# Attention block on one core: two y tiles leave PSUM ahead of k's third block, and ScalarE scales the modulation's rows

## The chip, the core and the metric

The kernel runs on one core of a Trainium2 chip. Its time is the device time of one execution in microseconds (us), and lower is better. A core has five engines that run at the same time and meet at semaphores: TensorE (PE, matmuls into the eight banks of PSUM), VectorE (DVE), ScalarE (ACT), GpSimd (POOL) and SyncE (SP, which issues the DMA transfers here).

## The reference, cut to what matters

For each of 16 batches of 512 rows by 512 columns, with 8 heads of 64 columns:

```
xn  = layernorm(x)
q   = softmax(xn @ Wq + bq)  over each head's 64 columns
k   = softmax(xn @ Wk + bk + mask)  over the 512 rows
v   = (xn @ Wv + bv) * mask
att = k^T v          per head, 64 x 64
y   = q att
scale, shift = split(silu(emb) @ W_emb + b_emb)     one row of each per batch
hh  = layernorm(y) * ln2_w * (1 + scale) + ln2_b * (1 + scale) + shift
out = x + silu(hh) @ W_out + b_out
```

The factor and the summand that stand behind layernorm(y) are the modulation: two rows of 512 numbers per batch. The kernel calls them `mod_rows` while all 16 batches lie side by side in SBUF, 128 columns to a quarter of the lanes, and `mod_all` when the two rows of one batch have been spread over all 128 lanes.

## The kernel before, in words

A batch is four tiles of 128 rows (t = 0 to 3); k is made transposed, in four blocks of 128 columns (f = 0 to 3). Every matrix product with a weight is three float16 products of high and low halves, so a tile takes 12 matmuls of 128x512. PE's order in a batch is k, v, q, attention, the output product of the batch before, y. The code of each engine is written out by hand in order, and the semaphores alone tie the engines together. Batch i of a function is its first argument, so `y_out(0, t)` belongs to the first batch and `k_out(1, f)` to the second. The banks are used twice over: `LOW` holds k and the output product, `HIGH` holds v, then q, then y. The second batch's v product of tile t therefore waits until `y_out(0, t)` on DVE has taken y's tile t from its bank (`y_ready`).

The places that the change touches:
- `h_scaling` on DVE finds one power of two for the modulation of all batches, `h_half`, scales `mod_cols` (used only in the last batch) and the two halves of `mod_rows` with it (L1018), and then makes two small scales (L1019, L1020). SP waits for both halves (`modrow_ready`), stores `mod_rows` to device memory in four transfers (L369), waits for those (`mod_stored`), and loads the first batch's two rows back, spread over the lanes, as `mod_all` (L282).
- Behind `h_scaling`, DVE evicts the second batch's k (`k_out`, L1026, with `k_biases`, L1033 and L1035), then takes y of the first batch (`y_out`, L1129), its statistics (L1134, L1138), and goes on to `centred` (L1052), which waits for `mod_all`, `modulated` (L1059), `v_out` (L1039), `v_low` (L1044), `silu` (L1064), `q_out_max` and so on, in this order on one engine.
- `x_sums(2)` on ACT makes the third batch's sums: four passes that sum (L591), then four that sum squares (L595). The second batch's k exponentials (`k_exp`, L669) follow.
- The second batch's attention product on PE (L1535) waits for the last `v_low`; its y product waits for `attention_low` (L1117) on DVE.

Of the kernel before, what the change touches and what calls it, by code (L numbers as in the profile page):

```python
# [9 lines left out]
ALU = mybir.AluOpType  # L10
ACT = mybir.ActivationFunctionType
# [12 lines left out]
def attention_kernel(nc, x, cond, mask, ln_w, ln_b, Wq, bq, Wk, bk, Wv, bv,  # L24
# [5 lines left out]
    NT = S // P  # L30
# [12 lines left out]
    with ctx:  # L43
        def sb(name, shape, dt=F32):
            return ctx.enter_context(nc.sbuf_tensor(name, shape, dt))

        def sem(name):
            return ctx.enter_context(nc.semaphore(name))
# [87 lines left out]
        mod_rows = sb("mod_rows", [P, 2, D // NG])  # L136
# [5 lines left out]
        def scalar_column():  # L142
            n = next(names)
            return scal[:, n:n + 1]
# [16 lines left out]
        h_bound, h_pow, h_inv, h_half, tanh_scale = (scalar_column() for _ in range(5))  # L161
# [42 lines left out]
        top_ready, top_read = sem("top_ready"), sem("top_read")  # L204
        bk_ready, bq_ready, bv_ready = sem("bk_ready"), sem("bq_ready"), sem("bv_ready")
        hscale_ready, modtop_ready, modrow_ready = sem("hscale_ready"), sem("modtop_ready"), sem("modrow_ready")
        small = sem("small")
        xstat_ready, xmv_ready, xhat_ready = (sem(n) for n in ("xstat_ready", "xmv_ready", "xhat_ready"))

# [3 lines left out]
        q_ready, qmax_ready, qsum_ready, qinv_ready = (  # L213
            sem(n) for n in ("q_ready", "qmax_ready", "qsum_ready", "qinv_ready"))
# [16 lines left out]
        modcol_turned, modcol_ready = sem("modcol_turned"), sem("modcol_ready")  # L231
# [16 lines left out]
        def xlo_count(n, t):  # L248

            return NT * (n - 3) + t + 1  # L250
# [300 lines left out]
        def _(act):  # L551
# [31 lines left out]
            def x_sums(n):  # L583

                act.wait_ge(x_loaded[n % NX], 16 * ((n + NX - 1) // NX))
                for t in range(NT):
                    if n < 4:
                        act.wait_ge(xplo_ready, NT * (n - 2) + t + 1)
                    else:
                        act.wait_ge(xlo_ready, xlo_count(n - 1, t))  # L590
                    nc.scalar.activation(xhat[:, t, :], xin[:, n % NX, t, :], ACT.Copy, scale=-X_ROOT / D,  # L591
                                         accum_out=x_mean[:, t:t + 1]).then_inc(xmean_ready, 1)
                for t in range(NT):
                    act.wait_ge(xmean_ready, NT * (n - 2) + t + 1)
                    nc.scalar.activation(xhat[:, t, :], xin[:, n % NX, t, :], ACT.Square, scale=X_ROOT, bias=x_mean[:, t:t + 1],  # L595
                                         accum_out=x_square[:, t:t + 1]).then_inc(xsquare_ready, 1)
# [15 lines left out]
            for name, src in (("ln_w", ln_w), ("ln_b", ln_b), ("bk", bk)):  # L612
                n = src.shape[0] // P
# [237 lines left out]
        def _(dve):  # L851
            steps = [0]

            def step(instruction):
                instruction.then_inc(small, 1)
                steps[0] += 1
                dve.wait_ge(small, steps[0])
# [23 lines left out]
            def power_below(power, value, least=2.0 ** -60):  # L881
                step(nc.vector.tensor_scalar(power, value, least, None, ALU.max))
                step(nc.vector.tensor_single_scalar(power.bitcast(I32), power.bitcast(I32), EXPONENT_BITS, ALU.bitwise_and))
# [123 lines left out]
            def h_scaling():  # L1007
                step(nc.vector.scalar_tensor_tensor(out=h_bound, in0=mod_top_all[:, 0:1], scalar=XHAT_MAX,
                                                    in1=mod_top_all[:, 1:2], op0=ALU.mult, op1=ALU.add))
                power_below(h_pow, h_bound, 2.0 ** -40)  # L1010
                step(nc.vector.reciprocal(h_inv, h_pow))
                step(nc.vector.tensor_scalar(h_half, h_inv, 2.0 ** 13, None, ALU.mult))
                dve.wait_ge(modcol_turned, 1)

                nc.vector.tensor_scalar(mod_cols[:], MODCOL_BANK[:, 0:2 * P].rearrange("p (c g b) -> p c g b", c=2, g=NG)[:, :, :, B - 1],
                                        h_half, None, ALU.mult).then_inc(modcol_ready, 1)
                for n in range(2):
                    nc.vector.tensor_scalar(mod_rows[:, n, :], mod_rows[:, n, :], h_half, None, ALU.mult).then_inc(modrow_ready, 1)  # L1018
                step(nc.vector.tensor_scalar(tanh_scale, h_pow, 2.0 ** -14, None, ALU.mult))  # L1019
                nc.vector.tensor_scalar(unscale["o"], unscale["o"], tanh_scale, None, ALU.mult).then_inc(hscale_ready, 1)  # L1020

            def k_out(i, f):
                if f == 0:
                    dve.wait_ge(maskadd_ready, i + 1)
                dve.wait_ge(kT_done, NF * i + f + 1)
                nc.vector.tensor_tensor_reduce(out=kT[:, f, :], in0=LOW[f][:], in1=mask_add[:], scale=unscale["k"],  # L1026
                                               scalar=-3.0e38, op0=ALU.add, op1=ALU.max,
                                               accum_out=k_max[:, f:f + 1]).then_inc(kT_ready, 1)

            def k_biases(i, half):  # L1030
                blocks = slice(2 * half, 2 * half + 2)
                dve.wait_ge(kT_ready, NF * i + 2 * half + 2)
                nc.vector.tensor_tensor(k_max[:, blocks], k_max[:, blocks], bk_col[:, blocks], ALU.add).then_inc(kmax_ready, 1)  # L1033
                dve.wait_ge(kmax_ready, 2 * i + half + 1)
                nc.vector.tensor_tensor(k_bias[:, blocks], bk_shift[:, blocks], k_max[:, blocks], ALU.subtract).then_inc(kbias_ready, 1)  # L1035
# [91 lines left out]
            def y_out(i, t):  # L1127
                dve.wait_ge(y_done, NT * i + t + 1)
                nc.vector.tensor_tensor(yhat[:, t, :].rearrange("p (h d) -> p h d", h=H), HIGH[t][:].rearrange("p (h d) -> p h d", h=H),  # L1129
                                        q_inv[:, t, :].unsqueeze(2).to_broadcast([P, H, DH]), ALU.mult).then_inc(y_ready, 1)  # L1130
# [9 lines left out]
            def first_body():  # L1140
                top_of_row("q")
                weight_power(w_pow["q"], w_inv["q"], top_in_bank("q"))
                ln_scaling("q")
                top_everywhere("q")
                unscaling("q")
                dve.wait_ge(bias_loaded, 16 * 3)
                v_scaling()
                for f in range(NF):
                    k_out(0, f)
                dve.wait_ge(bk_ready, 2)  # L1150
                k_biases(0, 0)
                k_biases(0, 1)
                for t in range(NT):
                    x_statistics(1, t)
                x_moments(1)
                for t in range(NT):
                    v_out(0, t)
                dve.wait_ge(bq_done, 1)
                nc.vector.tensor_tensor(bq_all[:], BQ_BANK[:], bq_all[:], ALU.add).then_inc(bq_ready, 1)
                weight_max("o", wo_raw)  # L1160
                v_low(0, 0)
                modulation()
                v_low(0, 1)
                q_out_max(0, 0)
                v_low(0, 2)
                q_out_max(0, 1)
                v_low(0, 3)
                q_out_max(0, 2)
                q_total(0, 0)
                q_out_max(0, 3)  # L1170
                q_total(0, 1)
                k_inverse(0)
                attention_out(0)
                top_of_row("mod")
                q_total(0, 2)
                attention_low(0)
                weight_power(w_pow["o"], w_inv["o"], top_in_bank("mod")[:, 2:3])
                nc.vector.tensor_scalar(w_scale["o"], w_inv["o"], 2.0 ** 13, None, ALU.mult).then_inc(wscale_ready, 1)
                unscaling("o")
                top_everywhere("mod")  # L1180
                q_total(0, 3)
                q_inverse(0)
                h_scaling()
                k_out(1, 0)
                k_out(1, 1)
                k_biases(1, 0)
                k_out(1, 2)
                k_out(1, 3)
                k_biases(1, 1)
                dve.wait_ge(qinv_ready, 1)  # L1190
                for t in range(NT):
                    y_out(0, t)
                for t in range(NT):
                    y_statistics(0, t)
                for t in range(NT):
                    y_moment(0, t)
# [466 lines left out]
```

## Time and profile before

| | |
|---|---|
| median of 3 runs | 779.65 us (779.64 to 780.39) |
| the profiled execution | 779.5 us, of which the span of its instructions is 777.7 us |
| busy, as the profile counts it | PE 97%, DVE 92%, ACT 77%, POOL 54% |

The profile is that of one execution. Times in its rows count from the start of the span; the execution's own time is 1.8 us longer than the span. "Idle" in a row is the time that the engine stood still just before it, and behind the arrow is the instruction whose semaphore ended that. Matmuls overlap, so a busy PE is not PE at its peak.

### The profile page before, as it was taken

Reading aid. Unit: us, or ns where it says so; the run is one execution under the profiler, and the core shown is the slowest. Engines: PE = TensorE matmul, PEld = TensorE weight load, DVE = VectorE, ACT = ScalarE, POOL = GpSimd, SP = SyncE. Lnnn points to the kernel's source line nnn. Section 1 sums busy time; section 2 is a strip of 40 time slices with the busy share of each in tenths; the row PEclk is TensorE's granted clock in tenths of the full one; section 3 lists DMA queues with packets and bytes.
Section 4 is the critical chain, followed back from the end, with each engine's and each line's share of the span. In section 5 each row is a group of like instructions: output and inputs, shape, how many; then the busy total and the mean of one; then the engine's idle time right before and its main releaser. Section 6 shows DMA issues by size and latency. Waiting matters only on the chain.

```text
span 777.7 us, 14993 instructions
## 1 busy us (share of the span) xinstructions
PE 750.9 (97%) x5279; PEld 370.8 (48%) x5279; DVE 714.4 (92%) x1282; ACT 597.4 (77%) x1469; POOL 417.6 (54%) x400
## 2 busy tenths in 40 slices
PE   5998979999999999999999999999999999999987
PEld 3444434454544445454444545445454544545443
DVE  6899999999989999999999999999999999999896
ACT  5789778787877878797777879878787977873764
POOL 1765884555544455555445555544555554457532
PEclk9999999999999999999999999999999999999999
DMA  9874866967677785766778675766858677573632
GB/s 312 315 148 88 190 136 167 166 170 148 150 152 139 173 163 162 149 157 148 144 170 164 163 156 148 161 140 176 162 163 150 149 162 141 121 163 95 105 59 108
DMA packets 288195, 121.22 MB, mean 156 GB/s; under 512 B 263580, under 2 KB 264296, under 8 KB 288120
## 3 DMA queue, kind: packets, MB, share of 16 engines
q1 hardware_dynamic: 287984, 120.17, 68.1%
q8 instruction: 41, 0.67, 0.4%
q14 instruction: 34, 0.28, 0.1%
q10 hardware_dynamic: 136, 0.10, 0.1%
HBM read 38.38 MB, written 16.84 MB: 71 GB/s over the span
## 4 chain that ended last, share of the span: by engine, by line
PE 68%; DVE 18%; ACT 7%; issue 3%; DMA 2%; POOL 0%; SPq 0%; DVEq 0%; ACTq 0%; POOLq 0%
PE bank L1359 63%; ACT q L689 3%; PE bank L1535 3%; DVE yhat L1059 2%; DVE v_split L1044 2%; DVE att_twice L1117 1%; DVE v L1039 1%; DVE kT L1026 1%; DVE h L1064 1%; DVE yhat L1052 1%; PE bank L1446 1%; ACT kq_split L693 1%; DVE q_max L1072 1%; DVE y_stats L1134 1%; DVE q L1069 1%
## 5 line engine op out<-in xcount | busy, mean ns | idle before, releaser
L1359 PE MATMUL bank<-wo_hi,hT 128*128 128x512 f16 x512 | 157.1, 382 | 1.0 <-POOL hT L448 0.8
L1359 PE MATMUL bank<-wv_hi,xT 128*128 128x512 f16 x504 | 153.7, 382 | 2.6 <-DVE yhat L1129 2.6
L1359 PE MATMUL bank<-wq_hi,xT 128*128 128x512 f16 x512 | 154.9, 379 | 0.0
L470 POOL TENSOR_TENSOR kq_split<-kT,kq_split 128x512 f16<-128x512 f32 x64 | 84.7, 1330 | 117.2 <-ACT kq_split L676 117.0
L1359 PE MATMUL bank<-xT,wk_hi 128*128 128x512 f16 x480 | 142.8, 379 | 0.0
L689 ACT ACTIVATE q<-q,q_bias 128x64 f32<-128x64 f32 x512 | 128.5, 333 | 17.1 <-DVE q_bias L1074 17.1
L474 POOL TENSOR_TENSOR kq_split<-q,kq_split 128x512 f16<-128x512 f32 x64 | 74.1, 1157 | 119.2 <-ACT kq_split L693 119.1
L1359 PE MATMUL bank<-wo_lo,hT 128*128 128x512 f16 x256 | 97.7, 382 | 0.0
L1359 PE MATMUL bank<-wq_lo,xT 128*128 128x512 f16 x256 | 97.0, 379 | 0.0
L466 POOL TENSOR_TENSOR xh_split<-h,xh_split 128x512 f16<-128x512 f32 x60 | 75.8, 1274 | 39.3 <-ACT xh_split L664 39.3
L1359 PE MATMUL bank<-wv_lo,xT 128*128 128x512 f16 x252 | 96.3, 382 | 0.0
L1359 PE MATMUL bank<-xT,wk_lo 128*128 128x512 f16 x240 | 91.0, 379 | 0.0
L454 POOL TENSOR_TENSOR xin<-xin,bo_all 128x512 f32<-128x512 f32 x64 | 86.0, 1374 | 0.0
L1359 PEld LDWEIGHTS bank<-wo_hi,hT 128*128 128x128 f16 x512 | 50.3, 98 | 62.4 <-issue 3.0
L1359 PEld LDWEIGHTS bank<-wv_hi,xT 128*128 128x128 f16 x504 | 49.6, 98 | 62.9 <-DVE yhat L1129 2.7
L1359 PEld LDWEIGHTS bank<-wq_hi,xT 128*128 128x128 f16 x512 | 50.1, 98 | 60.7 <-issue 0.4
L1044 DVE SCALAR_TENSOR_TENSOR v_split<-v,mask_col,v_split 128x512 f16<-128x512 f32 x64 | 60.0, 938 | 17.9 <-ACT v_split L680 17.8
L1064 DVE SCALAR_TENSOR_TENSOR h<-h,yhat 128x512 f32<-128x512 f32 x64 | 70.8, 1108 | 3.0 <-ACT h L831 3.0
L664 ACT ACTIVATE xh_split<-h 128x512 f16<-128x512 f32 x60 | 37.2, 623 | 46.9 <-DVE h L1064 45.8
L609 ACT ACTIVATE xhat<-xin,x_off,x_rstd 128x512 f32<-128x512 f32 x64 | 51.2, 803 | 28.7 <-POOL x_off L423 25.9
L669 ACT ACTIVATE kT<-kT,k_bias 128x512 f32<-128x512 f32 x64 | 45.5, 711 | 34.5 <-DVE k_bias L1035 34.4
L1359 PEld LDWEIGHTS bank<-xT,wk_hi 128*128 128x128 f16 x480 | 45.9, 98 | 52.6
(214 smaller groups left out, 1418.9 us busy)
## 6 DMA issues: line engine op xcount, KB each, us to landing
xin<-in_x SPq DMA_DIRECT2D x15, 1024.0 KB, 5.5
out<-xin SPq DMA_DIRECT2D x15, 1024.0 KB, 5.1
mod_all<-mod_rows_scratch SPq DMA_DIRECT2D x15, 512.0 KB, 4.3
mask_raw<-in_mask_BxSx_fk SPq DMA_DIRECT2D x16, 256.0 KB, 6.0
xin<-in_L_cond_W_emb SPq DMA_DIRECT2D x2, 1024.0 KB, 15.3
xin<-in_x SPq DMA_DIRECT2D x4, 256.0 KB, 3.8
h<-in_L_cond_Wk SPq DMA_DIRECT2D x4, 256.0 KB, 6.1
q<-in_L_cond_Wv SPq DMA_DIRECT2D x1, 1024.0 KB, 9.0
```

The costliest lines, as they stand in the source:

```text
L454: nc.gpsimd.tensor_tensor(xin[:, n % NX, t, :], xin[:, n % NX, t, :], bo_all[:], ALU.add).then_inc(xres_ready, 1)
L466: nc.gpsimd.tensor_tensor(h_split[:, t, LO], h[:, t, :], h_split[:, t, HI], ALU.subtract).then_inc(hlo_ready, 1)
L470: nc.gpsimd.tensor_tensor(k_split[:, f, LO], kT[:, f, :], k_split[:, f, HI], ALU.subtract).then_inc(klo_ready, 1)
L474: nc.gpsimd.tensor_tensor(q_split[:, t, :, LO, :], q[:, t, :].rearrange("p (h d) -> p h d", h=H), q_split[:, t, :, HI, :], ALU.subtract).t ...
L609: nc.scalar.activation(xhat[:, t, :], xin[:, n % NX, t, :], ACT.Identity, scale=x_rstd[:, t:t + 1], bias=x_off[:, t:t + 1]).then_inc(xhat_ ...
L664: nc.scalar.activation(h_split[:, t, HI], h[:, t, :], ACT.Copy).then_inc(hhi_ready, 1)
L669: nc.scalar.activation(kT[:, f, :], kT[:, f, :], ACT.Exp, bias=k_bias[:, f:f + 1], accum_out=k_sum[:, f:f + 1]).then_inc(kexp_ready, 1)
L689: nc.scalar.activation(head, head, ACT.Exp, bias=q_bias[:, t, e:e + 1]).then_inc(qexp_ready, 1)
L1044: nc.vector.scalar_tensor_tensor(out=v_split[:, t, LO, :], in0=v[:, t, :], scalar=mask_col[:, NT * i + t:NT * i + t + 1], in1=v_split[:, t ...
L1064: nc.vector.scalar_tensor_tensor(out=h[:, t, :], in0=h[:, t, :], scalar=1.0, in1=yhat[:, t, :], op0=ALU.add, op1=ALU.mult).then_inc(h_read ...
L1359: last = nc.tensor.matmul(dst, left, right, start=(n == 0), stop=(n == len(pairs) - 1))
L1535: last = nc.tensor.matmul(ATT_BANK[lanes, f * P:(f + 1) * P].rearrange("p (a c) -> p a c", a=2), k[:, f, part, b, lanes], v_split[:, b, :, ...
```

## The change

Two things move. First, DVE no longer scales the two halves of `mod_rows`; ACT does it, between the sums and the sums of squares of `x_sums(2)`, once `h_half` is there (a semaphore of its own, `hhalf_ready`). Secondly, `y_out(0, 0)` and `y_out(0, 1)` stand ahead of `k_out(1, 2)` on DVE instead of behind `k_biases(1, 1)`.

```
@@ scalar: x_sums(n), between the sums and the sums of squares
+                if n == 2:
+                    act.wait_ge(hhalf_ready, 1)
+                    act.wait_ge(modcol_turned, 1)
+                    for c in range(2):
+                        nc.scalar.activation(mod_rows[:, c, :], mod_rows[:, c, :], ACT.Copy, scale=h_half).then_inc(modrow_ready, 1)
@@ vector: h_scaling
-                step(nc.vector.tensor_scalar(h_half, h_inv, 2.0 ** 13, None, ALU.mult))
+                nc.vector.tensor_scalar(h_half, h_inv, 2.0 ** 13, None, ALU.mult).then_inc(hhalf_ready, 1)
+                dve.wait_ge(hhalf_ready, 1)
                 dve.wait_ge(modcol_turned, 1)
...
-                for n in range(2):
-                    nc.vector.tensor_scalar(mod_rows[:, n, :], mod_rows[:, n, :], h_half, None, ALU.mult).then_inc(modrow_ready, 1)
@@ vector: first_body
                 k_biases(1, 0)
+                dve.wait_ge(qinv_ready, 1)
+                y_out(0, 0)
+                y_out(0, 1)
                 k_out(1, 2)
                 k_out(1, 3)
                 k_biases(1, 1)
-                dve.wait_ge(qinv_ready, 1)
-                for t in range(NT):
-                    y_out(0, t)
+                y_out(0, 2)
+                y_out(0, 3)
```

DVE's order in the second batch before, from the eviction of k's first block to the first `centred` (`ISA` on a bank is `k_out`; its second row reads the running maximum):

```order
L1018 TENSOR_SCALAR mod_rows<-mod_rows,scal 128x128 x2
L1019 TENSOR_SCALAR scal<-scal 128x1
L1020 TENSOR_SCALAR scal<-scal 128x1
...
L1033 TENSOR_TENSOR k_max<-k_max,bk_col 128x2
L1035 TENSOR_TENSOR k_bias<-bk_shift,k_max 128x2
L1026 ISA kT,k_max<-bank,mask_add,scal 128x512
...
L1129 TENSOR_TENSOR yhat<-bank,q_inv 128x512 x4
L1134 BN_STATS y_stats<-yhat 128x6 x4
```

And DVE's order of the changed kernel at the same place (its lines stand six further down in the file):

```order
L1023 TENSOR_SCALAR mod_cols<-bank,scal 128x8
L1025 TENSOR_SCALAR scal<-scal 128x1
L1026 TENSOR_SCALAR scal<-scal 128x1
...
L1041 TENSOR_TENSOR k_bias<-bk_shift,k_max 128x2
L1135 TENSOR_TENSOR yhat<-bank,q_inv 128x512 x2
L1032 ISA kT,k_max<-bank,mask_add,scal 128x512
...
L1135 TENSOR_TENSOR yhat<-bank,q_inv 128x512 x2
L1140 BN_STATS y_stats<-yhat 128x6 x4
```

The two scalings have left DVE, and y's four evictions stand in two pairs, one on either side of k's third and fourth block. ACT's order of the changed kernel at `x_sums(2)`, where before the four passes of squares stood right behind the four sums:

```order
L592 ACTIVATE xhat,x_mean<-xin 128x512 [waits xplo_ready,x_loaded_2]
L592 ACTIVATE xhat,x_mean<-xin 128x512 [waits xplo_ready] x3
L599 ACTIVATE mod_rows<-mod_rows,scal 128x128 [waits modcol_turned,hhalf_ready]
L599 ACTIVATE mod_rows<-mod_rows,scal 128x128
L602 ACTIVATE xhat,x_square<-xin,x_mean 128x512 [waits xmean_ready] x4
L676 ACTIVATE kT,k_sum<-kT,k_bias 128x512 [waits kbias_ready]
```

The two scalings stand in front of the squares and of the second batch's exponentials. On PE, POOL and SP nothing changes its place.

## Rows read from the trace of the kernel before

**Rows 1.** The page: span, busy time by engine, the chain by engine

```profile
span 777.7 us, 14993 instructions
PE 750.9 (97%) x5279; PEld 370.8 (48%) x5279; DVE 714.4 (92%) x1282; ACT 597.4 (77%) x1469; POOL 417.6 (54%) x400
PE 68%; DVE 18%; ACT 7%; issue 3%; DMA 2%; POOL 0%; SPq 0%; DVEq 0%; ACTq 0%; POOLq 0%
```

**Rows 2.** The chain that ended last, 71 to 116 us: start, duration, what

```profile
71.26 0.69 SPq L369
...
73.25 2.70 DMA mod_rows_scratch<-mod_rows
75.97 4.17 DMA mod_all<-mod_rows_scratch
80.16 1.44 DVE yhat L1052 x2
...
100.07 0.61 DVE h L1064
...
115.75 33.11 PE bank L1359 x208
```

**Rows 3.** Timeline of DVE, 69 to 85 us: start, duration, instruction

```profile
69.11 2.12 DVE L1018 TENSOR_SCALAR mod_rows<-mod_rows,scal 128x128 f32<-128x128 f32 x2
71.15 0.14 DVE L1019 TENSOR_SCALAR scal<-scal 128x1 f32<-128x1 f32 x1
...
73.11 0.16 DVE L1035 TENSOR_TENSOR k_bias<-bk_shift,k_max 128x2 f32<-128x2 f32 x1
...
79.69 0.36 DVE L1138 BATCH_NORM_AGGREGATE y_mv<-y_stats 128x2 f32<-128x6 f32 x4
...
82.19 2.86 DVE L1052 SCALAR_TENSOR_TENSOR yhat<-yhat,y_mv,mod_all 128x512 f32<-128x512 f32 x2
```

**Rows 4.** Timeline of PE, 71 to 117 us, idle time in brackets

```profile
71.06 2.03 PE L1359 MATMUL bank<-att_twice,qT 128*128 128x64 f16 x64
75.67 0.39 PE L1359 MATMUL bank<-wv_hi,xT 128*128 128x512 f16 x1 [2.58 <-DVE yhat L1129]
...
87.72 0.38 PE L1359 MATMUL bank<-wq_hi,xT 128*128 128x512 f16 x1
...
100.17 1.98 PE L1535 MATMUL bank<-v_split,k 128*64 128x128 f16 x64 [1.93 <-issue]
...
115.75 1.56 PE L1359 MATMUL bank<-att_twice,qT 128*128 128x64 f16 x48 [2.77 <-DVE att_twice L1117]
```

**Rows 5.** Windows: stretch, length, busy by engine, PE's granted clock (1.00 full)

```profile
76.00:80.00 4.00, 4.00 (x13) 1.46 (x11) 4.00 (x11) 4.00 (x10) 2.89 (x3) 0.57 0.58 180
```

**Rows 6.** Timeline of ACT, 10 to 11 and 69 to 74 us

```profile
10.46 0.28 ACT L634 ACTIVATE cond_tanh<-bank 128x128 f32<-128x128 f32 x1 [0.36 <-PE bank L1411]
10.64 0.27 ACT L635 ACTIVATE cond_half<-bank 128x128 f32<-128x128 f32 x1
...
69.68 0.62 ACT L591 ACTIVATE xhat<-xin 128x512 f32<-128x512 f32 x1
...
70.29 0.71 ACT L595 ACTIVATE xhat<-xin,x_mean 128x512 f32<-128x512 f32 x1
...
73.30 0.72 ACT L669 ACTIVATE kT<-kT,k_bias 128x512 f32<-128x512 f32 x1
```

**Rows 7.** Timeline of POOL, 68 to 96 us

```profile
68.12 4.03 POOL L504 TENSOR_TENSOR hT<-hT,scal 128x512 f32<-128x512 f32 x4
...
80.20 0.20 POOL L437 TENSOR_TENSOR y_var<-y_mv,scal 128x4 f32<-128x4 f32 x1 [1.17 <-DVE y_mv L1138]
...
81.78 1.16 POOL L470 TENSOR_TENSOR kq_split<-kT,kq_split 128x512 f16<-128x512 f32 x1
...
89.16 6.29 POOL L482 TENSOR_TENSOR wo_lo<-hT,wo_hi 128x512 f16<-128x512 f32 x4
```

**Rows 8.** The tile mod_all, 60 to 125 us: duration in ns min/median/max

```profile
L1052 DVE SCALAR_TENSOR_TENSOR yhat<-yhat,y_mv,mod_all x7: 740/745/1643, 80.2 to 124.9; 128x512 f32<-128x512 f32 x7
```

**Rows 9.** Time to landing: the 15 loads of mod_all, then the four stores

```profile
DMA to landing us min/median/max: 3.8/4.3/4.8
DMA to landing us min/median/max: 1.9/2.5/3.1
```

More of the change, by code:

```diff
@@ L206, in attention_kernel @@
         hscale_ready, modtop_ready, modrow_ready = sem("hscale_ready"), sem("modtop_ready"), sem("modrow_ready")
+        hhalf_ready = sem("hhalf_ready")
         small = sem("small")
```

## The prediction

> **What bounds the kernel now.** The page comes first: PE is busy for 97% of the span and is 68% of the chain that ended last [rows 1]. That average hides where the change lies, at 69 to 80 us in the second batch, so the chain of waits is read next, in order of time, over that stretch. There it does not run through PE at all. It goes from the scaled modulation rows to SP's four stores (first issue at 71.26), to the landing of the last store (2.70 us from its issue), to the load of `mod_all` (4.17 us, landed at 80.14), and into DVE's first `centred` at 80.16; from there it stays on DVE up to 100.07 at least, and reaches PE at 115.75 with the second batch's y product [rows 2]. The reader is to see two things in this. What ends last at 80 us is a load through device memory, and DVE's own work ahead of it, whose last instruction ends at 79.69 + 0.36 = 80.05, is done 0.1 us earlier [rows 3]: two paths arrive nearly together. And PE, timeline next, has stood still for 2.58 us ahead of the v product, for 1.93 ahead of attention and for 2.77 ahead of the y product [rows 4], so it is not what bounds this stretch. From 115.75 us the chain goes on with 33 us of PE in one piece. A gain counts if it reaches 115.75.
>
> **The two scalings leave DVE.** They start at 69.11, and the instruction behind them starts at 71.15 [rows 3]: DVE's order gets shorter by 2.04 us. They are dear for 128x128 because POOL's four multiplications of 128x512, 4.03 us from 68.12, run beside them [rows 7].
>
> **They come to ACT.** The place is behind the last sum, where now the first square starts, at 70.29 [rows 6]. `h_half` is there by then, since DVE's scaling that needs it starts at 69.11. No row has ACT scale 128x128 by a column, so I bound it. The nearest rows are the two 128x128 activations at 10.46 and 10.64: 0.18 us from start to start, 0.27 long. A pass over 128x512 whose bias comes from a column takes 0.71 where one with constants takes 0.62 [rows 6], so a column may add 0.1. Cheap: both rows scaled at 70.29 + 0.18 + 0.27 = 70.74. Dear: 70.29 + 0.28 + 0.37 = 70.94. Now it is 69.11 + 2.12 = 71.23. The stores can start 0.29 to 0.49 us earlier; I take 0.3, since these do read their factor from a column.
>
> **What follows on SP and in the DMA queues.** The stores, the wait for them and the load keep their order and sizes. With the times of now, `mod_all` lands at 80.14 - 0.3 = 79.84. This is the step on which the number rests: the move saves DVE 2.04 us, but takes only 0.3 off the path that ends last.
>
> **y's two tiles go ahead.** `k_biases(1, 0)` ends at 73.11 + 0.16 = 73.27 now, so at 71.23 after the cut. PE's y products run from 71.06 for 2.03 us whatever DVE does [rows 4], a quarter for each tile, so the first tile's is done at about 71.6 to 71.8 and `y_out(0, 0)` waits some 0.5 us. Queued behind that wait on DVE are the second y tile and k's blocks 2 and 3; with two y tiles of about 0.65 us ahead of it, block 2 comes at about 73.0, where now it comes behind 73.27, so ACT's exponentials, which wait for it, lose nothing. The rest is the same instructions in another order: DVE's last y moment comes at 80.05 - 2.04 + 0.5 = 78.5. It then stands still for 1.3 us until `mod_all` lands. What is late next, where the scalings were, is that load.
>
> **PE.** `y_out(0, 0)` is through at about 72.4, before the y products end at 73.09, so the idle 2.58 us ahead of the v product go. The lower clock behind it goes too if it came from that gap: 0.57 over 4 us [rows 5] is 4 x 0.43 = 1.7 us lost. PE would finish the v product near 83.4 instead of 87.72. None of that reaches the end. The q products need `v_out` and attention needs `v_low`, both behind `centred` on DVE, so these start 0.3 us earlier and no more, and PE's idle time in front of q and attention grows from 1.93 to about 1.93 + 4.3 - 0.3 = 5.9 us, in pieces.
>
> **ACT and POOL.** ACT's squares come 0.36 to 0.56 us later; the exponentials at 73.30 start up to 0.5 later. What covers this: the low halves and turns of k and x that follow are needed by PE at 100 and 117 us. POOL's idle 1.17 us for y's moments [rows 7] goes, so its `k_low(1, 3)` comes about 1 us sooner.
>
> **The unknown.** From 80 to 96 us DVE and POOL get in each other's way: the same `centred` takes 0.74 us alone and 1.64 beside a POOL instruction, 0.90 more [rows 8], as at 82.19, where two take 2.86 [rows 3]. POOL has nine such instructions there, the last four from 89.16 [rows 7]. They shift against DVE by fractions of a microsecond both ways, and whether one more or one less stands in front of DVE can't be read from before: plus or minus 0.90, taken as 0.
>
> The Trainium skill (page "SBUF — State Buffer", section "Who interferes with whom") says that VectorE and GpSimd share a pair of SBUF ports under an exclusive lock, held for a whole instruction, when a VectorE instruction has two inputs in SBUF and GpSimd reads SBUF. By that, an instruction that just misses the pair would wait for all of POOL's 1.16 us [rows 7], not for 0.90, and the sum would be uncertain by 0.26 more on either side; the trace shows 0.90, and I keep to that.
>
> **Sum.** Span 777.7 - 0.3 = 777.4; profiled execution 779.5 - 0.3 = 779.2. The median of the runs is 0.15 above that execution: 779.65 - 0.3, about 779.4 us. That is within 0.2% (1.6 us), which is about what a measurement of this kernel can tell from no change.
>
> **Rivals.**
>
> *DVE's saving arrives whole.* If `mod_all` landed by 78.5, DVE would go on at once, 1.6 us sooner than now: 778.0. It takes 1.6 us off the stores and the load, of which the earlier start gives 0.3. For it: the four stores land in 1.9 to 3.1 us and the loads in 3.8 to 4.8 [rows 9], so at the short ends 0.8 and 0.4 more could come, 1.5 in all; the last store took 2.70. Against: the load of now, 4.17, is near the median 4.3 already, and both ends at once are unlikely. 12%.
>
> *The move does nothing.* The last transpose of q is still on its way at 71 us, and if the stores are held up behind it, or ACT is slower than the dear bound by 0.3, `mod_all` lands when it does now: 779.65. 14%.
>
> *Slower: PE's clock.* The clock stood at the lower of its two levels (1.2 of 2.4 GHz) on the stretch behind today's 2.58 us gap. The new idle time, 5.9 us in pieces up to attention, could bring it there again, during attention and the output product. PE has 2.77 us in hand ahead of the y product at 115.75; at half clock every 2 us of work cost 1, so up to 5.5 us at the lower level are free, and a stretch like today's (1.7 lost) costs nothing. Only if it lasts longer does this decide: over all of attention and the output product, from 100.17 to 115.75 - 2.77 = 112.98, it would cost 12.8 - 2.8 = 10 us, 789.6. Against: behind the gaps of 1.93 and 2.77 us the matmuls run at about 0.03 us each, 64 in 1.98 and 48 in 1.56, as the 64 in 2.03 do that no gap precedes [rows 4]. 6%.
>
> The Trainium skill (page "TensorE: Matmul & The Clock Gate", section "What's actually happening") calls the lower level the default, which activity lifts; by that, PE's new waiting is a risk, and the trace shows one such stretch.
>
> **How the numbers follow.** The load still decides: 68%, 779.4, its own range 778.2 (cheap ACT, one POOL instruction less: 0.5 + 0.9) to 780.3 (0.3 gained, 0.9 lost). The range for all is 778.0 to 780.4, which takes in the first two rivals and leaves out the slow one and the tails. Faster by over 0.2%, that is below 778.1: most of the first rival and a little of the main case, 11%. Slower by over 0.2%: the clock, and two POOL instructions more, 7%. The rest, 82%, within 0.2%.
>
> **What the new profile would show.** Right: no scaling on DVE at 69 us; two activations of 0.3 to 0.4 us on ACT at 70.3; first store at about 70.95; no idle time ahead of the v product and full clock at 76 to 80 us; an idle stretch of about 1.3 us on DVE ahead of the first `centred`, ended by the load of `mod_all` near 79.8; longer idle times of PE ahead of q and attention; the y product at about 115.4. Wrong: `centred` starting near 78.5 with no wait (the first rival), `mod_all` landing at 80.1 or later (the second), or a lower clock behind 97 us that reaches the y product (the third).

## The result, and the profile after

The changed kernel takes 777.57 us in the median of 13 runs (776.3 to 778.49); the kernel before, run beside it, 779.65 (13 runs, 778.54 to 781.63). The ratio is 0.9971, interval [0.9964, 0.9979]: 0.3% faster, and below the range. One profiled execution among the experiments (e5's) came out several times too long and is not read; e9 repeats that kernel.

The page after, beside [rows 1]: the span is 1.4 us shorter, and DVE is busy for 2.6 us less; neither says where.

```profile
span 776.3 us, 14994 instructions
...
PE 751.2 (97%) x5279; PEld 371.6 (48%) x5279; DVE 711.8 (92%) x1280; ACT 597.8 (77%) x1471; POOL 417.2 (54%) x400
```

At the place of the change the trace shows nearly all that was predicted, and no gain. The chain of waits of the kernel after, in order of time (start, duration, what), beside [rows 2]:

```profile
70.68 0.59 ACT mod_rows L599 x2
71.29 0.69 SPq L370
...
73.28 2.75 DMA mod_rows_scratch<-mod_rows
76.05 4.35 DMA mod_all<-mod_rows_scratch
...
80.43 2.32 DVE yhat L1058 x2
...
116.20 0.80 PE bank L1367 x22
```

DVE's, ACT's and PE's timelines there (idle time ahead of a row in brackets, and what ended it), beside [rows 3, 4, 6]:

```profile
78.88 0.36 DVE L1144 BATCH_NORM_AGGREGATE y_mv<-y_stats 128x2 f32<-128x6 f32 x4
80.43 2.32 DVE L1058 SCALAR_TENSOR_TENSOR yhat<-yhat,y_mv,mod_all 128x512 f32<-128x512 f32 x2 [1.18 <-DMA mod_all<-mod_rows_scratch]
```

```profile
70.58 0.68 ACT L599 ACTIVATE mod_rows<-mod_rows,scal 128x128 f32<-128x128 f32 x2
```

```profile
100.61 0.61 PE L1543 MATMUL bank<-v_split,k 128*64 128x128 f16 x15 [3.55 <-issue]
...
116.20 0.98 PE L1367 MATMUL bank<-att_twice,qT 128*128 128x64 f16 x28 [1.54 <-DVE att_twice L1123]
```

Two traces do not begin at the same instant, so a common mark is needed: PE ends a wait of 0.9 us at 62.97 us before and at 63.26 after, ahead of everything that is changed; the difference, 0.29, is to be taken off. So read, ACT ends the scalings at 70.97, against DVE's 71.23; the first store is issued at 71.00, against 71.26; but the last store and the load took 0.05 and 0.18 us longer, and `mod_all` lands at 80.11, against 80.14. DVE's y moments end at 78.95, and it waits 1.18 us for the load. The v product runs without the gap, and PE waits before q and attention instead. From the mark to the second batch's y product are 116.20 - 63.26 = 52.94 us, against 52.78 before: nothing gained.

The time was gained 100 and 240 us later, in batches that the diff does not touch. PE's y products of four batches, before and then after:

```profile
206.39 1.30 PE L1359 MATMUL bank<-att_twice,qT 128*128 128x64 f16 x39
253.29 0.89 PE L1359 MATMUL bank<-att_twice,qT 128*128 128x64 f16 x25 [0.77 <-DVE att_twice L1117]
343.93 2.03 PE L1359 MATMUL bank<-att_twice,qT 128*128 128x64 f16 x64
390.13 1.06 PE L1359 MATMUL bank<-att_twice,qT 128*128 128x64 f16 x31 [0.72 <-DVE att_twice L1117]
```

```profile
206.84 0.83 PE L1367 MATMUL bank<-att_twice,qT 128*128 128x64 f16 x23
252.91 1.27 PE L1367 MATMUL bank<-att_twice,qT 128*128 128x64 f16 x38 [0.58 <-DVE att_twice L1123]
343.55 2.03 PE L1367 MATMUL bank<-att_twice,qT 128*128 128x64 f16 x64
388.87 2.03 PE L1367 MATMUL bank<-att_twice,qT 128*128 128x64 f16 x64
```

From one batch's y product to the next the kernel takes 45.32 us, in both traces and in nearly every batch. Before, two batches take longer: 253.29 - 206.39 = 46.90 and 390.13 - 343.93 = 46.20. After, they take 46.07 and 45.32: 0.83 and 0.88 us less, 1.71 together. What stands out inside them is, on DVE, a late start and one slow instruction each. DVE's timeline before, in these two batches:

```profile
218.37 0.16 DVE L1035 TENSOR_TENSOR k_bias<-bk_shift,k_max 128x2 f32<-128x2 f32 x1
218.80 0.69 DVE L879 TENSOR_TENSOR xh_split<-xhat,xh_split 128x512 f16<-128x512 f32 x1 [0.27 <-ACT xh_split L581]
...
222.00 1.65 DVE L1059 SCALAR_TENSOR_TENSOR yhat<-yhat,y_rstd,mod_all 128x512 f32<-128x512 f32 x1
...
350.70 0.36 DVE L1138 BATCH_NORM_AGGREGATE y_mv<-y_stats 128x2 f32<-128x6 f32 x4
351.34 1.41 DVE L1052 SCALAR_TENSOR_TENSOR yhat<-yhat,y_mv,mod_all 128x512 f32<-128x512 f32 x2 [0.28 <-issue]
...
359.54 1.64 DVE L1059 SCALAR_TENSOR_TENSOR yhat<-yhat,y_rstd,mod_all 128x512 f32<-128x512 f32 x1
```

The same after:

```profile
218.80 0.16 DVE L1041 TENSOR_TENSOR k_bias<-bk_shift,k_max 128x2 f32<-128x2 f32 x1
218.88 0.69 DVE L886 TENSOR_TENSOR xh_split<-xhat,xh_split 128x512 f16<-128x512 f32 x1
...
222.09 0.75 DVE L1065 SCALAR_TENSOR_TENSOR yhat<-yhat,y_rstd,mod_all 128x512 f32<-128x512 f32 x1
...
350.61 1.40 DVE L1058 SCALAR_TENSOR_TENSOR yhat<-yhat,y_mv,mod_all 128x512 f32<-128x512 f32 x2
...
358.80 0.75 DVE L1065 SCALAR_TENSOR_TENSOR yhat<-yhat,y_rstd,mod_all 128x512 f32<-128x512 f32 x1
```

Before, DVE starts at 218.80 and 351.34 some 0.35 us late (0.27 and 0.28 of idle time, where such rows otherwise overlap by 0.08), and some instructions later one `modulated` takes 1.65 instead of 0.75. The second follows from the first, as POOL's rows (before, then after) show:

```profile
221.88 1.22 POOL L470 TENSOR_TENSOR kq_split<-kT,kq_split 128x512 f16<-128x512 f32 x1 [5.87 <-ACT kq_split L676]
```

```profile
222.32 1.53 POOL L471 TENSOR_TENSOR kq_split<-kT,kq_split 128x512 f16<-128x512 f32 x1 [5.87 <-ACT kq_split L683]
```

Before, `modulated` comes 0.12 us behind POOL's start and pays 0.90; after, it comes 0.23 us ahead of it, and POOL takes 1.53 instead of 1.22. In the other batch it comes 0.41 us behind POOL's start (359.13) before, and 0.24 ahead of it (359.04) after. The Trainium skill (page "SBUF — State Buffer", section "Who interferes with whom") says that issue order decides which of the two waits; here the trace agrees, at 0.90 us for 0.35 us of order.

For the late start itself the view names a releaser at 218.80, ACT's high half at L581. It isn't one: after, the same DVE instruction starts at 218.88, and the ACT row of the same kind is then still running, to 218.32 + 0.63 = 218.95:

```profile
218.32 0.63 ACT L582 ACTIVATE xh_split<-xhat 128x512 f16<-128x512 f32 x1
```

At 351.34 the view says "issue", that is, nothing. What the two late rows have in common shows when DVE's records are counted from 0, waits included: they are numbers 447 and 703, 256 apart. The change takes two rows out of DVE's stream ahead of both (1538 records instead of 1540). In the table below, a late row is one of this kind: DVE stands idle for about a quarter of a microsecond ahead of it, and nothing that the trace shows held it.

### The profile page after: what moved, and what is told of

It is laid out like the page before. It is cut to its first block, busy times and chain, and to the rows that moved or that the text cites. A ratio compares the mean times of both kernels' runs of the same rounds, so it can differ in the third digit from the quotient of the medians.

```text
span 776.3 us, 14994 instructions
## 1 busy us (share of the span) xinstructions
PE 751.2 (97%) x5279; PEld 371.6 (48%) x5279; DVE 711.8 (92%) x1280; ACT 597.8 (77%) x1471; POOL 417.2 (54%) x400
## 4 chain that ended last, share of the span: by engine, by line
PE 69%; DVE 18%; ACT 7%; issue 3%; DMA 2%; SPq 0%; ACTq 0%; DVEq 0%
PE bank L1367 63%; ACT q L696 3%; PE bank L1543 3%; DVE v_split L1050 2%; DVE yhat L1058 1%; DVE yhat L1065 1%; DVE h L1070 1%; DVE kT L1032 1%; DVE v L1045 1%; DVE y_stats L1140 1%; DVE yhat L1135 1%; PE bank L1454 1%; ACT kq_split L700 1%; DVE q_max L1078 1%; DVE att_twice L1123 1%
```

## The experiments

Two theories. **Place in the stream:** DVE starts late at fixed row numbers; the change gains because it moves the later rows by two, onto instructions that the late start does not hurt, and would gain the same by any such move. **The site:** the gain is made by what the change does between 69 and 116 us. The table has all runs. "Moved by" is how far rows stand from their old number at 447 and 703; "to y" is the time from the mark to the second batch's y product; then the two batches that differ. Each ratio is to runs of the kernel before beside it on the same chip.

| kernel | moved by | late rows | to y | batch to 253 us | batch to 390 us | us | ratio to before, interval |
|---|---|---|---|---|---|---|---|
| before | 0 | 447, 703 | 52.78 | 46.90 | 46.20 | 779.65 | 1 |
| the change | -2 | none | 52.94 | 46.07 | 45.32 | 777.57 | 0.9971 [0.9964, 0.9979] |
| e1 reorder only | 0 | 447, 703 | 53.89 | 47.10 | 46.20 | 780.76 | 1.0013 [1.0005, 1.0022] |
| e2 move only | -2 | none | 53.13 | 46.07 | 45.32 | 776.09 | 0.9959 [0.9946, 0.9972] |
| e3 change, two writes | -1 | none | 52.95 | 46.06 | 45.32 | 777.70 | 0.9970 [0.9960, 0.9981] |
| e4 before, six writes | +5 | 319 | 52.78 | 45.59 | 45.32 | 778.55 | 0.9987 [0.9976, 0.9997] |
| e5 change, three writes | 0 | not read | | | | 779.92 | 1.0001 [0.9991, 1.0011] |
| e6 move, earlier | -2 | none | 52.54 | 45.84 | 45.32 | 776.13 | 0.9960 [0.9948, 0.9972] |
| e7 change, earlier | -2 | none | 52.54 | 46.06 | 45.32 | 777.63 | 0.9962 [0.9950, 0.9975] |
| e8 before, three writes | +2 | none | 52.92 | 46.05 | 45.32 | 777.75 | 0.9975 [0.9966, 0.9985] |
| e9 as e5 | 0 | 447, 703 | 53.23 | 46.72 | 46.21 | 780.14 | 1.0001 [0.9987, 1.0014] |
| e10 before, two writes | +1 | 1215 | 52.85 | 45.57 | 45.32 | 778.51 | 0.9977 [0.9968, 0.9986] |
| e11 move only, three writes | 0 | 447, 703 | 53.11 | 47.04 | 46.24 | 778.91 | 0.9986 [0.9976, 0.9996] |
| e12 reorder, three writes | +2 | none | 53.88 | 46.01 | 45.32 | 777.58 | 0.9968 [0.9956, 0.9981] |
| e13 before, two in mid | 0, then +2 | 447 | 52.80 | 46.61 | 45.32 | 778.25 | 0.9988 [0.9976, 1.0000] |
| e14 change, two in mid | -2, then 0 | 703 | 53.01 | 46.06 | 46.21 | 777.84 | 0.9978 [0.9968, 0.9988] |

**Parts of the change.** e1 has only the last hunk of the diff, the order of y and k; e2 has all the others, the move of the scalings.

> Only the order of y's tiles and k's blocks is changed; the two scalings stay on DVE, so DVE's stream has as many rows as before. Place-in-stream theory (the gain comes from a late DVE instruction at a fixed place of DVE's stream, rows 447 and 703 of the trace before, which the two rows taken away moved off short instructions): no gain, 779.5, both late instructions there again at 218.8 and 351.3 us. Site theory (the gain is made between 69 and 116 us by PE's gap and low clock going away): the v product comes sooner here too, so most of the gain, 778 or less.

> Only the two scalings go to ACT; the order of y and k is that of before. DVE's stream is two rows shorter. Place-in-stream theory: the whole gain, 777.6, with no late instruction at 218 and 351 us. Site theory, if PE's gap is what counts: DVE's two microseconds saved shorten that gap by most of its 2.58 us, so part of the gain, 778 to 779. If it is the reorder alone that counts: 779.5.

e1 did not gain: both late rows are there, and it lost 1.1 us on the way to the y product, at 95 us. There `silu` of two tiles takes 2.54 us where it took 1.58, and the `v_low` behind it 1.64 where it took 0.74, both beside POOL's instructions; some of that had been won at 82 us. DVE's timeline in e1:

```profile
94.66 2.54 DVE L1064 SCALAR_TENSOR_TENSOR h<-h,yhat 128x512 f32<-128x512 f32 x2
97.12 1.64 DVE L1044 SCALAR_TENSOR_TENSOR v_split<-v,mask_col,v_split 128x512 f16<-128x512 f32 x1
```

e2 gained the whole and more, with the y product no earlier (53.13).

**The rows moved without the change.** The writes stand where DVE is idle for 1.05 us (1.06 in the change), ahead of the last sum over q:

```diff
                 top_everywhere("mod")
+                for c in range(N):
+                    nc.vector.memset(scal[:, 40 + c:41 + c], 0.0)
                 q_total(0, 3)
```

> The whole change, and two DVE writes of one column of zeros in the idle time of 0.98 us that DVE has ahead of the last sum over q, near 66 us. They cost nothing where they stand and put every later DVE instruction back to its old place in the stream. Place-in-stream theory: the gain is gone, 779.4, and DVE starts late by some 0.36 us at rows 447 and 703 again, with the 1.64 us instructions behind. Site theory: nothing lost, 777.6.

> The kernel before with six such writes at the same place, and nothing of the change. The late places of the stream then fall on what were rows 441 and 697, each behind an instruction of 0.67 to 0.74 us that covers 0.36 us. Place-in-stream theory: faster without the change, 777.6. Site theory: 779.5, or 0.1 to 0.3 more if the writes cost something.

In e3 the rows did not come back to their old places: a wait's own record went with the first write, so that N writes move the rows by N - 1. It tells that two writes cost nothing that can be measured. e4 gained 0.13%, 1.0 us, without anything of the change; the late rows at 218 and 351 us are gone, and one appeared at another place, row 319. That is half of the 2.2 us by which its two batches are shorter than before, and 777.6 was expected. Of its twelve executions five had a mean granted PE clock of 0.996, with a median of 777.85 us, and seven 0.993, with 779.51, so the shortfall stands in the latter; the kernel before shows no such difference (779.86 and 779.83 beside it), and this is left open. DVE's timeline in e4:

```profile
154.18 0.69 DVE L1097 TENSOR_REDUCE att_sum<-bank 128x256 f32<-128x512 f32 x1 [0.26 <-issue]
```

319, 447 and 703 are each 63 more than a multiple of 128.

> The kernel before with three writes of one column and nothing of the change, a control for e4: rows 447 and 703 are then what were 445 and 701, still behind instructions of 0.15 to 0.16 us. Place-in-stream theory: late places exposed as before, 779.7. If the writes by themselves made e4 faster: 778.6 here too.

> The kernel before with two writes: every row behind 66 us moves by one, since a wait's own row goes; 447 and 703 are then what were 446 (a wait right ahead of the late instruction) and 702 (0.15 us long). e8, a move by two, had no late row, against what was expected. If only the old places are hit: 777.8. If a short instruction at the boundary is enough: 779.7.

e8 was expected to gain nothing and gained 1.9 us: the row numbers were right, the idea that a short instruction at such a number is enough was not. The first theory's "onto instructions that the late start does not hurt" is not what the traces show either: in the seven kernels with "none" the late start is gone altogether. DVE's timeline in e8 has neither late start, though row 447 is now `k_bias`, behind a `k_max` of 0.16:

```profile
218.35 0.16 DVE L1035 TENSOR_TENSOR k_bias<-bk_shift,k_max 128x2 f32<-128x2 f32 x1
218.43 0.69 DVE L879 TENSOR_TENSOR xh_split<-xhat,xh_split 128x512 f16<-128x512 f32 x1
...
350.12 1.40 DVE L1052 SCALAR_TENSOR_TENSOR yhat<-yhat,y_mv,mod_all 128x512 f32<-128x512 f32 x2
```

e10, moved by one, gained the same. Its late row is 1215 (9 x 128 + 63), in `att_sum` as in e4; in both kernels the batch in which that row stands takes 45.32 us all the same, so this late start costs nothing. DVE's timeline in e10:

```profile
608.60 0.69 DVE L1097 TENSOR_REDUCE att_sum<-bank 128x256 f32<-128x512 f32 x1 [0.26 <-issue]
```

**The change with the rows put back.** e5 and e9 are the change with three writes, e11 is e2 with three.

> The whole change, and three writes of one column where e3 had two: one of e3's replaced a wait's own row, so that its stream came out one row short of the kernel before (1539 rows against 1540). Now each row behind 66 us has its old number again. Place-in-stream theory: DVE is late again by about 0.3 us at rows 447 and 703 and loses the 0.83 and 0.88 us that e1 to e4 show there, so 1.7 us slower than the change, about 779.3. Theory that the gain belongs to the change itself: 777.6, as in e3.

> The kernel of e5 once more, for its trace. e5's time was that of the kernel before. Place-in-stream theory: DVE late by about 0.3 us at rows 447 and 703, the instructions of 1.64 us behind both, PE's idle times of 0.6 to 0.8 us at 240, 253 and 390 us back; at 116 us no more than 0.3 away from the kernel before. If the three writes cost something by themselves, the loss shows ahead of 116 us instead.

> Only the scalings go to ACT (e2), and three writes put DVE's rows back to their old numbers. Place-in-stream theory: e2 less the 1.7 us of the two late places, 777.8. If e2's gain lies in the move itself: 776.1.

The gain of the change is gone twice: 1.0001 and 1.0001. PE's clock doesn't explain it: at a mean granted clock of 0.996 e5's eight executions have a median of 779.92 us, e9's three 779.92, and the change's ten 777.90. e9's y product stands 0.45 us further from the mark than before, where at most 0.3 was expected, and the batch behind it takes 46.63 us, where PE's clock fell (last section). e9's DVE timeline has both late rows back, and both slow `modulated`:

```profile
220.26 0.69 DVE L886 TENSOR_TENSOR xh_split<-xhat,xh_split 128x512 f16<-128x512 f32 x1 [0.27 <-ACT xh_split L582]
...
223.47 1.65 DVE L1065 SCALAR_TENSOR_TENSOR yhat<-yhat,y_rstd,mod_all 128x512 f32<-128x512 f32 x1
...
352.84 1.41 DVE L1058 SCALAR_TENSOR_TENSOR yhat<-yhat,y_mv,mod_all 128x512 f32<-128x512 f32 x2 [0.28 <-issue]
...
361.04 1.65 DVE L1065 SCALAR_TENSOR_TENSOR yhat<-yhat,y_rstd,mod_all 128x512 f32<-128x512 f32 x1
```

e11 loses 0.27% against e2, 2.1 us, where 1.7 were expected, and keeps 0.14%. Its trace has the y product at 53.11 and no batch faster than before, and part of the 0.14% goes with PE's clock: at 0.996 e11's six executions have a median of 780.04, against 780.56 of the kernel before beside it, and four of its eleven ran at 0.998. What is left, 0.5 us, may be the move's own; that isn't shown.

**One late row without the other.** The writes stand in the fifth batch, between the two rows; e13 has them in the kernel before, e14 in the change:

```diff
                 q_out_max(i, 2)
+                if i == 4:
+                    for c in range(2):
+                        nc.vector.memset(scal[:, 40 + c:41 + c], 0.0)
                 if more:
                     q_total(i, 1)
```

> The kernel before with two writes in the fifth batch, near 243.7 us, between rows 447 and 703. Rows behind are moved by two, those ahead stand as before. Place-in-stream theory: the late start at 218.8 us stays, that at 351 us goes, and with it its 0.88 us and no more: 0.9 faster than the kernel before, half of what e8 and e10 gained. If writes help wherever they stand, or an early effect decides: as e8 (2 faster), or nothing.

> The whole change with two writes at the same place, near 243.7 us. Rows from there on have the numbers of the kernel before, those ahead of it the change's. Place-in-stream theory: no late start at 218 us, the one at 351 us back: 0.9 of the gain lost, ratio to the kernel before about 0.998 to 0.999. If the gain is the change's own: 777.6, ratio 0.997.

In the traces both came out as the place in the stream has it. e13's batch to 390 us takes 45.32, with row 447 late and 703 not; e14's takes 46.21 (46.20 before), with 703 late and 447 not. The slow `modulated` goes with the late row: 1.64 and then 0.75 us in e13's two batches, 0.75 and then 1.65 in e14's. The times agree but don't decide: e13's interval reaches 1, and e14's overlaps that of the change, of whose gain it lost about 0.5 us by the ratios, where 0.9 was expected. Over all kernels, those with rows 447 and 703 both late have ratios of 0.9986 to 1.0013, those with one of the two 0.9978 and 0.9988, those with neither 0.9959 to 0.9987. DVE's timelines, e13 and then e14:

```profile
219.64 0.69 DVE L879 TENSOR_TENSOR xh_split<-xhat,xh_split 128x512 f16<-128x512 f32 x1 [0.27 <-ACT xh_split L581]
...
351.77 1.41 DVE L1052 SCALAR_TENSOR_TENSOR yhat<-yhat,y_mv,mod_all 128x512 f32<-128x512 f32 x2
```

```profile
218.47 0.69 DVE L886 TENSOR_TENSOR xh_split<-xhat,xh_split 128x512 f16<-128x512 f32 x1
...
350.54 1.42 DVE L1058 SCALAR_TENSOR_TENSOR yhat<-yhat,y_mv,mod_all 128x512 f32<-128x512 f32 x2 [0.26 <-issue]
```

**The load of mod_all.** e6 and e7 put the scalings ahead of ACT's third sum:

```diff
                 for t in range(NT):
+                    if n == 2 and t == 2:
+                        act.wait_ge(hhalf_ready, 1)
+                        act.wait_ge(modcol_turned, 1)
+                        for c in range(2):
+                            nc.scalar.activation(mod_rows[:, c, :], mod_rows[:, c, :], ACT.Copy, scale=h_half).then_inc(modrow_ready, 1)
                     if n < 4:
```

> As e2 (only the scalings go to ACT), but ahead of ACT's third sum and not behind its fourth, 1.2 us sooner; the rows of DVE are those of e2. The recorded step that mod_all's load decides at 80 us: mod_all lands 1.2 us sooner, near 78.5, DVE's wait of 1.38 us ahead of the first centred goes, and if no POOL instruction more gets in DVE's way the y product at 116 us and the end come up to 1.2 us sooner than in e2: 774.9. Rival, that what DVE gains at 80 us is lost again to POOL's instructions before 100 us: 776.1, as e2, with the wait gone all the same.

> The whole change, with the scalings ahead of ACT's third sum. The load decides: 1.2 us sooner than the change, 776.4. DVE's gain is lost to POOL's instructions: 777.6. The reorder, which cost 1.0 us in e1, shows its price without the load in the way as the difference to e6.

The load did decide at 80 us: in e6 DVE goes from its last y moment into `centred` with no idle time in brackets (DVE's timeline in e6; its mark is at 63.13).

```profile
79.04 1.74 DVE L1057 SCALAR_TENSOR_TENSOR yhat<-yhat,y_mv,mod_all 128x512 f32<-128x512 f32 x2
```

Of the 1.2 us, 0.59 reach the y product in e6's trace (52.54 against 53.13) and 0.40 in e7's. The times show none of it: 776.13 against e2's 776.09, 777.63 against the change's 777.57. e2 and e6 are the fastest here; their intervals overlap the change's.

**The reorder without a late row.** e12 is e1 with three writes.

> Only y's order is changed (e1), with three writes, so that no late place is exposed, as in e8. The reorder costs 1.1 us at 96 to 98 us in e1's trace, where two DVE instructions come to stand behind POOL's. If that is its price: e8 and 1.1, 778.9. If that depends on fractions of a microsecond that the writes shift: 777.8, as e8.

The expected 778.9 missed, and 777.8 came near, but not for its reason: the trace keeps the 1.1 us lost on the way to the y product (53.88). It wins 1.4 back behind the last y product, where PE's clock stayed up (last section), of which 0.6 is left at the end of the span. Two executions at a mean granted clock of 0.996 were as fast, though (777.44 and 777.49, against 777.58 to 778.17 at 0.998), so why e12 is fast stays open. The reorder's price of 1.1 us is thus shown in the traces of e1 and e12, and in the times of e1 alone; between e6 and e7 there is none in the trace (52.54 both).

## Why the prediction was wrong

- **The scalings on ACT, stores, load:** right in kind, and near in size. 0.39 us each and 0.29 from start to start are just beyond the dear bound (0.37 and 0.28), so the stores came 0.26 us sooner, outside 0.29 to 0.49 (0.3 taken). That the stores and the load would take as long as before was assumed: they took 0.23 longer, and `mod_all` landed 0.03 sooner, not 0.3. That is the second rival, "the move does nothing", at this place.
- **"The load still decides":** shown at this place, by the wait of 1.18 us (1.3 forecast) and by e6. DVE's 2.04 us were saved and then waited away, and PE waited 3.55 us before attention instead of 1.93.
- **The y product at 115.4:** no; it came 0.16 us later than before, on the common mark. With the rows put back, the change measures 1.0001 [0.9991, 1.0011], that is -0.7 to +0.9 us: the 0.3 forecast lies in it, and nothing can't be told from it.
- **PE's clock (third rival):** it did fall behind the longer wait, to 0.72 at 100 to 104 us (1.00 is 2.4 GHz, 0.50 is 1.2). It took 1.2 of the 2.77 us that PE had in hand ahead of the y product, and so cost nothing. Windows of PE after (busy time, granted clock, DMA share, GB/s), where the stretch of [rows 5] is at full clock:

```profile
76.00:80.00 4.00, 4.00 (x20) 1.00 0.71 175
...
100.00:104.00 4.00, 3.40 (x67) 0.72 0.42 82
```

- **The step that failed** is the bound: "A gain counts if it reaches 115.75", and with it the sum, which has no term for anything behind the second batch's y product: that was put at nothing without a reason. It took for granted that the batches behind run as before when nothing in them is edited and nothing ahead of them comes at another time. They did not: two rows fewer in DVE's stream made two of them 0.83 and 0.88 us shorter, 1.71 us of the 2.1 measured. The one term that the sum had, 0.3 us sooner at 115.75, came out as 0.16 later. The rest of the 2.1 lies within what the traces differ by ahead of the mark (it stands at 62.31 to 63.26) and behind the last y product (28.33 to 30.38 us), and isn't traced further.
- **The price was known, the place was not.** The forecast carried 0.90 us for each DVE instruction behind POOL, from [rows 8], and looked for it between 80 and 96 us only. The late rows at 218.80 and 351.34 stood in the trace before, and so did the two batches of 46.90 and 46.20 us among those of 45.32: 2.5 us that the prediction never looked at.

What stays open is what makes DVE late there. Each late start falls on a row 63 beyond a multiple of 128, in all the traces that were read, whatever instruction stands there; but not each such row is late. The two queues of instructions on the page (packets, MB, share) suggest a cause:

```profile
q8 instruction: 41, 0.67, 0.4%
q14 instruction: 34, 0.28, 0.1%
```

0.28 MB in 34 packets are 8.2 KB each. The Trainium skill (page "Vector Engine (DVE) Microarchitecture Reference", section "Instruction fetch and dispatch (NX sequencer)") gives 64 bytes to an instruction; by that such a packet would be 128 instructions (an estimate), the spacing of the late rows. The Trainium skill (page "Runtime: NRT & Kernel Launch", section "Instruction fetch mechanics") has blocks of 16 KiB, 256 instructions, whose crossing is mostly hidden. If the late rows are such crossings, the trace agrees that most are hidden; on the spacing it differs, since 319 and 447 are 128 apart, and the measurement decides. That the late start is the arrival of such a block was argued from these sizes, and no run here shows it. The traces' own DMA records speak against its simple form. The 34 packets are not DVE's alone: DVE, ACT, POOL and SP have 4285 records in the trace before, 126 to a packet. And in none of the twelve late starts does a packet of either queue land in the half microsecond ahead of it: ahead of 351.34, the last of q14's had landed at 331.82, and the next began at 353.67.

## What to carry to other kernels

When a change adds or takes away instructions of an engine, everything behind in its stream changes its place, and a control is cheap: give the kernel before the same number of rows, or the changed kernel its old number, with instructions that stand in idle time. In a kernel of equal batches, lay the batches side by side first: those that take longer than the others show where time can be had, or lost, by a change elsewhere. And a gain of a few tenths of a per cent isn't yet the gain of the edit.

## What was not expected of the hardware

A delay of 0.35 us on DVE cost 0.83 to 0.88 us at PE, through the order in which DVE's `modulated` and a POOL instruction started.

PE's clock behind a wait is not the same from one trace to the next. Behind the wait of 2.77 us ahead of the second y product, before and then e10 (windows as above):

```profile
116.00:120.00 4.00, 4.00 (x67) 1.00 0.43 153
```

```profile
116.00:120.00 4.00, 4.00 (x39) 0.57 0.52 182
```

In e10 the batch that follows takes 46.97 us instead of 45.32. e9's and e13's traces have the same wait of 2.77 us, 0.62 and 0.63 behind it, and batches of 46.63 and 46.93. Behind the last y product the same, before and then e12:

```profile
748.00:752.00 4.00, 4.00 (x40) 0.60 0.22 42
```

```profile
748.00:752.00 4.00, 4.00 (x42) 1.00 0.03 5
```

From the start of the last y product to the next matmul behind a wait 13.19 us pass before (747.94 to 761.13), and 11.75 in e12 (747.20 to 758.95); e2's trace has the same 11.76. That is 1.4 us which one trace has and another lacks, and no row was found ahead of it that tells which. It differs between executions of one kernel too: of 94 executions of the kernel before, 54 have a mean granted clock of 0.996 and a median of 779.92 us, and ten have 0.998 and 778.58. What is left between e2 and the change, 1.5 us, is as large, but isn't this alone: at 0.998 e2's four executions have a median of 775.89 and the change's three 777.19. That difference stays open.
